# Attention and FFN block on 8 cores: the last stage's work reordered, the residual kept in the x buffer

### What is the reference?

```python
def _layernorm(x, axis=-1, eps=1e-5):
    m = jnp.mean(x, axis=axis, keepdims=True)
    v = jnp.var(x, axis=axis, keepdims=True)
    return (x - m) / jnp.sqrt(v + eps)
...
def reference(...):   # x: (8, 2048, 2048); 16 heads of 128; one batch element per core
    def _L0_attn_ref(x, W_Q, W_K, W_V, W_O, b_Q, b_K, b_V, b_O):
...
        q = jnp.einsum('bpd,hde->bphe', x, W_Q) + b_Q
        k = jnp.einsum('bpd,hde->bphe', x, W_K) + b_K
        v = jnp.einsum('bpd,hde->bphe', x, W_V) + b_V
        scores = jnp.einsum('bqhe,bkhe->bhqk', q, k) / ATTN_SCALE
...
        attn = jax.nn.softmax(scores, axis=-1)      # causal
        z = jnp.einsum('bkhe,bhqk->bqhe', v, attn)
        out = jnp.einsum('bqhe,hed->bqd', z, W_O) + b_O
        return out
    def _L0_ffn_ref(x, weight, bias):
        def binarize_weight(w):
            alpha = jnp.mean(jnp.abs(w), axis=tuple(range(1, w.ndim)), keepdims=True)
            bw = jnp.where(w >= 0, 1.0, -1.0) * alpha
            return jax.lax.stop_gradient(bw - w) + w
        return jnp.einsum('bsi,oi->bso', x, binarize_weight(weight)) + bias
    x = x + _layernorm(_L0_attn_ref(_layernorm(x), W_Q, W_K, W_V, W_O, b_Q, b_K, b_V, b_O))
    x = x + _layernorm(_L0_ffn_ref(_layernorm(x), weight, bias))
    return x
```

### What does the change do?

The residual sum `x2` is written into the x buffer `xin[par]` itself, and so the load of x for tile i waits for `gp_x3[i-2]`, its last reader, where it waited for `gp_x2[i-2]`. `ln3` gets two buffers; the second is `v_sb`, unused in this stage. `emit_back` is cut into `emit_back_tr_ffn` (transposes, their copies, FFN matmuls) and `emit_back_tail`. The order of emission becomes front_pe(i), back_tr_ffn(i-1), front_ln2(i), front_chain(i), back_tail(i-1). The first copy of the transposes waits for half of them only, and the matmuls of the first three column blocks wait for the first copy only. A doubled wait of tile 0 is dropped.

```diff
--- before.py
+++ after.py
@@ -710,6 +710,8 @@
     dv_ln3_prev = 0
     out_prev = 0
     xc_t = {}
+    pe_tr3_d = {}
+    ln3v = [ln3, v_sb[:, 0:DM]]
     projb = [psA[:, 0:PSW], psA[:, 512:512 + PSW],
              psB[:, 0:PSW], psB[:, 512:512 + PSW]][:NPS]
     ffnb = [psC[:, 0:PSW], psC[:, 512:512 + PSW],
@@ -719,7 +721,7 @@
     def emit_front_pe(i):
         nonlocal sc_r2_prev
         par = i % 2
-        wait = [("DV", gp_x2[i - 2])] if i - 2 in gp_x2 else \
+        wait = [("DV", gp_x3[i - 2])] if i - 2 in gp_x3 else \
             [("PE", B0_PE), ("DV", B0_DV), ("SC", B0_SC), ("GP", B0_GP),
              (XAs[3], xa_tot[3])]
         xc_t[i] = p.op("sync", lambda e, i=i, par=par: e.dma_start(
@@ -798,53 +800,59 @@
         if i == 0:
             wait += [(FWs[0], fw_tot2[0]), (FWs[1], fw_tot2[1]),
                      ("DV", B_DV)]
-        if i == 0:
-            wait += [(FWs[0], fw_tot[0]), (FWs[1], fw_tot[1]), ("DV", B_DV)]
         p.drain("vector")
         gp_x2[i] = p.op("vector", lambda e, par=par: e.scalar_tensor_tensor(
-            x2, s1, rstd[0][:, 0:1], xin[par], ALU.mult, ALU.add),
+            xin[par], s1, rstd[0][:, 0:1], xin[par], ALU.mult, ALU.add),
             wait=wait, inc="DV")
-        aggr3 = emit_ln_stats(x2, 1, [("DV", gp_x2[i])], war_sc=sc_r3_prev)
+        aggr3 = emit_ln_stats(xin[par], 1, [("DV", gp_x2[i])],
+                              war_sc=sc_r3_prev)
         sc_r3 = emit_rstd(1, aggr3, war_dv=dv_ln3_prev)
         sc_r3_prev = sc_r3
         p.drain("vector")
-        dv_ln3[i] = p.op("vector", lambda e: e.tensor_scalar(
-            ln3, x2, mv2[1][:, 0:1], rstd[1][:, 0:1],
-            ALU.subtract, ALU.mult), wait=[("SC", sc_r3)], inc="DV")
+        w3 = [("SC", sc_r3), ("PE", pe_tr3_d.get(i - 2, 0))]
+        if i == 1:
+            w3.append(("PE", B_PE))
+        dv_ln3[i] = p.op("vector", lambda e, par=par: e.tensor_scalar(
+            ln3v[par], xin[par], mv2[1][:, 0:1], rstd[1][:, 0:1],
+            ALU.subtract, ALU.mult), wait=w3, inc="DV")
         dv_ln3_prev = dv_ln3[i]
 
-    def emit_back(i):
-        nonlocal sc_r4_prev, out_prev
+    def emit_back_tr_ffn(i):
         par = i % 2
         wait = [("DV", dv_ln3[i]),
                 ("SC", sc_s2.get(i - 1, B_SC if i == 0 else 0))]
         if i == 0:
             wait.append(("DV", B_DV))
+        pe_half = 0
         for c in range(NCH):
             w = wait if c == 0 else ()
             buf = psD_bf if c < hn else psE_bf
             cc = c % hn
-            tgt = p.op("tensor", lambda e, c=c, buf=buf, cc=cc: e.transpose(
-                buf[:, cc * 128:(cc + 1) * 128], ln3[:, c * 128:(c + 1) * 128],
-                eye_sb[:]), wait=w, inc="PE" if c == NCH - 1 else None)
+            tgt = p.op("tensor", lambda e, c=c, buf=buf, cc=cc, par=par:
+                       e.transpose(buf[:, cc * 128:(cc + 1) * 128],
+                                   ln3v[par][:, c * 128:(c + 1) * 128],
+                                   eye_sb[:]), wait=w,
+                       inc="PE" if c in (hn - 1, NCH - 1) else None)
+            if c == hn - 1:
+                pe_half = tgt
         pe_tr3 = tgt
-        p.drain("vector")
-        p.op("vector", lambda e: e.tensor_copy(
-            ln3t[:, 0:hn * 128], psD_bf[:, 0:hn * 128]), wait=[("PE", pe_tr3)])
-        p.drain("vector")
+        pe_tr3_d[i] = pe_tr3
+        dv_lo = p.op("vector", lambda e: e.tensor_copy(
+            ln3t[:, 0:hn * 128], psD_bf[:, 0:hn * 128]),
+            wait=[("PE", pe_half)], inc="DV")
         dv_ln3t[i] = p.op("vector", lambda e: e.tensor_copy(
             ln3t[:, hn * 128:NCH * 128], psE_bf[:, 0:(NCH - hn) * 128]),
-            inc="DV") if NCH > hn else p.op(
-            "vector", lambda e: e.tensor_copy(
-                ln3t[:, 0:hn * 128], psD_bf[:, 0:hn * 128]), inc="DV")
+            wait=[("PE", pe_tr3)], inc="DV") if NCH > hn else dv_lo
         for c in range(NCH):
             for s in range(NPS):
                 wait = []
-                if c == 0 and s == 0:
-                    wait = [("DV", dv_ln3t[i]),
-                            ("SC", sc_s2.get(i - 1, B_SC if i == 0 else 0))]
-                    if i == 0:
-                        wait.append(("DV", B_DV))
+                if c == 0:
+                    wait = [("DV", dv_ln3t[i] if s == NPS - 1 else dv_lo)]
+                    if s == 0:
+                        wait.append(
+                            ("SC", sc_s2.get(i - 1, B_SC if i == 0 else 0)))
+                        if i == 0:
+                            wait.append(("DV", B_DV))
                 p.op("tensor", lambda e, c=c, s=s: e.matmul(
                     ffnb[s], ln3t[:, c * 128:(c + 1) * 128],
                     bwt3[:, c, s * 512:s * 512 + PSW],
@@ -854,6 +862,10 @@
                 ffnb[s], oner_sb[:], fb_sb[0:1, s * 512:s * 512 + PSW],
                 start=False, stop=True), inc="PE" if s == NPS - 1 else None)
         pe_ffn[i] = tgt
+
+    def emit_back_tail(i):
+        nonlocal sc_r4_prev, out_prev
+        par = i % 2
         wait = [("PE", pe_ffn[i]), ("DV", dv_ln3[i]),
                 ("DV", dv_x3ts.get(i - 1, 0))]
         if i < 2:
@@ -891,8 +903,8 @@
             x3buf, s2buf, rstd[2][:, 0:1], corr[:, 2:3],
             ALU.mult, ALU.add), wait=wait, inc="DV")
         p.drain("vector")
-        gp_x3[i] = p.op("vector", lambda e: e.tensor_tensor(
-            x3buf, x3buf, x2, ALU.add), inc="DV")
+        gp_x3[i] = p.op("vector", lambda e, par=par: e.tensor_tensor(
+            x3buf, x3buf, xin[par], ALU.add), inc="DV")
         out_prev = p.op("gpsimd", lambda e, i=i: e.dma_start(
             out_h.ap()[i * 128:(i + 1) * 128, :], x3buf),
             wait=[("DV", gp_x3[i])], inc="OUT0", incn=16)
@@ -916,11 +928,14 @@
     for i in range(NT):
         if i >= pre:
             emit_front_pe(i)
+        if i > 0:
+            emit_back_tr_ffn(i - 1)
         emit_front_ln2(i)
+        emit_front_chain(i)
         if i > 0:
-            emit_back(i - 1)
-        emit_front_chain(i)
-    emit_back(NT - 1)
+            emit_back_tail(i - 1)
+    emit_back_tr_ffn(NT - 1)
+    emit_back_tail(NT - 1)
 
     p.op("sync", lambda e: e.nop(),
          wait=[("OUT0", p.cnt("OUT0"))])
```

### What did one profiled run look like?

One profiled execution on the slowest core, in us unless ns is written; L12 is line 12 of the kernel. 1 busy time (PEld: TensorE's weight loads), 2 busy tenths in 40 slices (PEclk: granted clock), 3 DMA queues, 4 the chain that ended last, 5 costly groups with the idle time before them and its releaser, 6 DMA issues.

```text
span 2573.8 us, 27199 instructions; the slowest of 8 cores (2567.9 to 2574.3 us)
## 1 busy us (share of the span) xinstructions
PE 1915.3 (74%) x8336; PEld 820.2 (32%) x8336; DVE 990.7 (38%) x1760; ACT 554.1 (22%) x737; POOL 239.2 (9%) x558
## 2 busy tenths in 40 slices
PE   1557797887887877977878878874358788787873
PEld 1322332332332323323323323332223333333331
DVE  3543233332333332333323333326663443535343
ACT  1224214123033132141240330421001111111110
POOL 1001111111011011011111111110000000000000
PEclk9779898898898998988988989986669898888986
DMA  6231121111221211211204234204321221212110
GB/s 157 100 56 16 22 29 15 21 23 15 27 25 13 30 22 16 29 15 21 29 12 56 26 47 60 42 5 153 112 74 42 82 67 57 82 41 82 41 58 33
DMA packets 178474, 119.32 MB, mean 46 GB/s; under 512 B 168100, under 2 KB 168100, under 8 KB 170148
## 3 DMA queue, kind: packets, MB, share of 16 engines
q0 software_dynamic: 107200, 75.51, 16.9%
q1 hardware_dynamic: 71140, 42.07, 5.9%
HBM read 125.97 MB, written 25.17 MB: 59 GB/s over the span
## 4 chain that ended last, share of the span: by engine, by line
PE 53%; DVE 17%; ACT 11%; issue 9%; DVEq 4%; POOL 4%; DMA 2%; ACTq 1%; POOLq 0%; SPq 0%
PE psA L362 9%; PE psB L362 9%; PE psE L659 7%; ACT ptil L586 5%; PE psC L848 5%; PE psC L362 5%; DVEq L58 4%; DVE st L210 3%; PE psC L622 3%; PE psD L848 2%; PE psE L848 2%; POOL ptil L612 2%; PE psD L362 2%; PE psE L362 2%; DMA c<-x 2%
## 5 line engine op out<-in xcount | busy, mean ns | idle before, releaser
L641 DVE TENSOR_TENSOR ptil<-ptil,c 128x512 bf16<-128x512 bf16 x640 | 220.4, 421 | 479.6 <-ACT c L631 479.6
L362 PE MATMUL psA<-arena_a,wbuf 128*128 128x512 bf16 x1024 | 305.0, 385 | 5.0 <-ACT arena_a L276 3.1
L362 PE MATMUL psB<-arena_a,wbuf 128*128 128x512 bf16 x1024 | 303.6, 383 | 3.2 <-ACT arena_a L276 3.2
L659 PE MATMUL psE<-ptil,v 128*128 128x512 bf16 x640 | 188.4, 390 | 51.6 <-DVE ptil L641 51.6
L622 PE MATMUL psC<-ptil,onem_sb 128*128 128x512 bf16 x640 | 182.5, 399 | 52.1 <-POOL ptil L609 25.1
L586 ACT ACTIVATE ptil<-psA,mbias 128x1024 bf16<-128x1024 f32 x160 | 178.3, 1114 | 183.4 <-PE psE L659 78.1
L848 PE MATMUL psC<-arena_a,c 128*128 128x512 bf16 x512 | 168.4, 413 | 57.0 <-DVE c L835 57.0
L612 POOL TENSOR_TENSOR ptil<-ptil,tri_sb 128x128 bf16<-128x128 bf16 x256 | 108.6, 424 | 890.5 <-ACT ptil L586 890.4
L490 ACT ACTIVATE srow<-srow 1x1 f32<-1x1 f32 x32 | 6.5, 203 | 821.2 <-DVE srow L485 821.2
L586 ACT ACTIVATE ptil<-psB,mbias 128x1024 bf16<-128x1024 f32 x160 | 177.2, 1107 | 0.0
L572 PE MATMUL psA<-qt,kt 128*128 128x512 bf16 x320 | 109.4, 427 | 78.3 <-ACT ptil L586 50.9
(11 more groups left out here) (120 smaller groups left out, 2203.9 us busy)
## 6 DMA issues: line engine op xcount, KB each, us to landing
c<-fw POOLq DMA_DIRECT2D x16, 1024.0 KB, 5.1
ptil<-x SPq DMA_DIRECT2D x16, 1024.0 KB, 6.0
out<-wbuf POOLq DMA_DIRECT2D x16, 1024.0 KB, 4.6
wbuf<-wq POOLq DMA_DIRECT2D x16, 512.0 KB, 6.7
wbuf<-wk POOLq DMA_DIRECT2D x16, 512.0 KB, 6.6
c<-x SPq DMA_DIRECT2D x8, 1024.0 KB, 5.7
wbuf<-wv POOLq DMA_DIRECT2D x16, 512.0 KB, 6.9
zs<-c SPq DMA_DIRECT2D x64, 128.0 KB, 1.9
```

Of the source, the lines that this page charges most:

```text
L362: e.matmul(banks[bidx], wslot[sl][:, c * 128:(c + 1) * 128], ln1t3[:, c, s * SLW:(s + 1) * SLW], start=(c == 0), stop=(c == NCH - 1)),
L641: dv_norm[j] = p.op("vector", lambda e, j=j, g=g: e.tensor_tensor(pslot[j], pslot[j], rbc[g % 2], ALU.mult), wait=wait, inc="DV")
L659: pe_av = p.op("tensor", lambda e, j=j, chunks=chunks: e.matmul(psE[:, 0:GQ], v_sb[:, j * 128:(j + 1) * 128], pslot[j], start=(j == 0), st ...
```

### How fast was the old version?

| What | us |
|---|---|
| median of 3 runs | 2576.53 (2576.03 to 2576.88) |
| the profiled execution's own time | 2575.97 |
| its span on the slowest core (core 7) | 2574.3 |
| spans of the 8 cores | 2567.9 to 2574.3 |
| PE busy | 1915.3 (74%) |
| DVE busy | 990.7 (38%) |
| ACT busy | 554.1 (22%) |
| PE busy, DVE busy from 2300 to 2400 us | 84.92, 37.81 |
| mean granted clock of TensorE from 2300 to 2400 us | 0.90 |

### What was predicted before the run?

TensorE was taken to bound the last stage, at 40.96 us a tile. Fourteen tiles at 15 us more (+210) and 21 less at the end, net +189 to +195, gave about 2768 us, range 2740 to 2800.

### Did it help?

The kernel now needs 7.6% more time.

The kernel after takes 2772.36 us, the one before 2576.15 us in the same session. The ratio is 1.0758 (95% interval 1.0746 to 1.0771): 7.6% slower, inside the predicted range and 4 us from its centre. The times are medians over all executions of a kernel, some of which are slower by several per cent because the cores of one die show a lower granted clock; the ratios are of the others alone. The profiled execution spans 2768.1 us on its slowest core, core 3, against 2574.3 us.

The account below looks back on a forecast made before the run.

Parts of the forecast that it names:

- A prefetch becomes a serial chain: Last stage, ahead of proj(i): tail 10.9 us, issue about 0.5, landing 9.4, perhaps 0.5 more; TensorE idles 21.3 us.
- Period 55.9 us: Last stage, per tile: idle 21.3, proj 16.7, transposes and copies about 3, FFN 14.9; 15 us more than 40.96.
- The end, 21 us less: Last tile: FFN(15) follows FFN(14) without the tail between them, about 19 instead of 40 us.
- The balance: Whole kernel: +210 us over fourteen tiles and -21 at the end, net +189 to +195, about 2768 us.
- The other side, 2442 us if z were not held: Last stage: z read not held by the x load's wait, period 32.8 us; faster by over 0.2% given 0.03.

### Why was the prediction right?

The main cause of the slowdown is that TensorE waits 22.8 us a tile for the read of z, the operand of the next projection (proj). This read stands behind the x load on SyncE's queue, and the change made the x load wait for the last add of the tile two back. That add is the end of the tail, the normalising and adding that follow the FFN, and that FFN stands directly ahead of the projection that needs z. This is shown in three ways. With the two issues swapped and every wait kept, the kernel takes 2422.7 us instead of 2772.4. With only the wait of the x load moved in the kernel before, that one takes 2902.6 us instead of 2575.8. With the load made to wait for the instruction that makes `ln3` (and the residual left out of the output), in the queue order x, then z, the kernel after takes 2422.1 us. In the traces TensorE waits 14 times for z, 22.8 us each, in the kernel after and 23.4 us each with the wait alone moved; in the two fast variants never.

Point by point:

- **A prefetch becomes a serial chain: right.** The prediction said that TensorE would idle for a tail of 10.9 us, an issue of 0.5, a landing of z of 9.4 and 0.5 more for the store beside it, 21.3 us. The trace shows 22.8. Of the missing 1.5 us about 0.8 are the landing, 10.6 to 10.7 us where 9.9 were allowed; 0.3 are the issue, as z goes out 0.8 us after the add and not 0.5. The rest lies between the landing and the first matmul: where z landed after 10.9 us, the matmul began 11.3 us after the issue.
- **Period 55.9 us, one FFN's end to the next: right.** The prediction added this idle stretch, 16.7 us of proj at a clock still low, 3 of transposes and their copies, and 14.9 of FFN. From the first FFN's end to the 15th the period is 787.46 / 14 = 56.25 us, against 574.50 / 14 = 41.04 before. The difference is 15.2 us a tile, or 213 us; predicted was 210. The idle stretch is 1.5 us longer and the other terms take some of it back: transposes and copies take 1.7 us, not 3, and proj 16.4 or 17.7 us in turn, not 16.7, as its granted clock is 0.91 or 0.84.
- **The end, 21 us less: wrong.** The FFN of the last tile, FFN(15), was expected to follow FFN(14) by 19 us, without a tail between them. It follows by 29.60 us, 10.5 less than the 40.08 of before. In the last two calls the tail of tile 14 is emitted ahead of the copies of tile 15 on VectorE, so these wait for the tail: TensorE stands 8.0 us for them, the longest such wait in the stage, and the FFN behind this wait takes 17.8 us and not 14.9. The order of emission was read for the loop and not for its last turn. The trace of the kernel after:

```profile
2720.89 1.01 ACT L883 COPY wbuf<-psC 128x1024 f32<-128x1024 f32 x1 [4.72 <-PE psE L861]
...
2729.26 2.29 DVE L906 TENSOR_TENSOR wbuf<-wbuf,ptil 128x2048 f32<-128x2048 f32 x1
2731.47 0.68 DVE L840 COPY c<-psD 128x1024 bf16<-128x1024 bf16 x1
...
2732.44 1.01 PE L856 MATMUL psC<-arena_a,c 128*128 128x512 bf16 x2 [8.05 <-DVE c L840]
...
2750.49 1.01 ACT L883 COPY wbuf<-psC 128x1024 f32<-128x1024 f32 x1 [23.54 <-PE psE L861]
```

- **What the prediction left out: the start, 8.7 us less.** The first FFN ends at 1933.4 us instead of 1942.1 us. The copies of its transposes no longer stand behind the statistics, so that it starts 5.8 us earlier, and after a wait of 0.7 instead of 6.1 us it takes 2.9 us less. Its first matmul before, and after:

```profile
1923.83 1.01 PE L848 MATMUL psC<-arena_a,c 128*128 128x512 bf16 x2 [6.14 <-DVE c L835]
...
1918.07 0.59 PE L856 MATMUL psC<-arena_a,c 128*128 128x512 bf16 x2 [0.71 <-DVE c L840]
```

- **The balance:** 213 - 10.5 - 8.7 = 194 us, which is the difference of the two spans (2768.1 - 2574.3). The errors at the start and at the end cancel by luck, so the sum hit better than its terms. These terms gave 210 - 21 = 189 us; for the 6 us that the prediction adds on top of it, up to 195, it names no term.
- **The other side, 2442 us if z were not held: right in kind, and too cautious.** The prediction named this as the strongest way to the other side, with a turn of 32.8 us, and held the queue's order against it. The two runs without the stall take 2422 us. Their turn is 31.43 us, as transposes and copies take less than the 3 us allowed.

Most of what the reordering is worth can be seen even under the stall: the moved wait alone costs 327 us, and the whole change 196, so the rest of the change gives back about 130 us. With z read first, and so without the stall, the change gains 153 us against the kernel before. The kernel after was therefore a good change with one wait in the wrong place of a queue.

The Trainium skill, "DMA: Bandwidth & Descriptors", section "Issuing engines are not separate DMA queues", says that issuing from several engines saves only the sequencer's time to initiate a DMA, "which is usually small relative to the DMA itself". For the issue alone this case agrees (0.4 us an issue against 7 to 11 us of landing). But an issuing engine also sits out the waits in front of its issues: with z behind an x load that waits for the last add this costs 350 us here. Whether issuing z from another engine does as well as the swap was not tried.

TensorE runs its projection at 0.84 to 0.91 of full clock after 22.8 idle us and at 1.00 in the turn of 31.43 us without a gap. The Trainium skill, "TensorE: Matmul & The Clock Gate", section "HAM oscillation — how this bites in real kernels", describes such a clock that falls in DMA waits and comes back; the trace agrees, with a granted clock of 0.55 in the stretch that holds the wait. Against the 14.9 us of the same matmuls at 1.00 it costs 1.5 to 2.8 us a tile, about a tenth of the wait ahead of it.

### What carries over to other kernels?

When a change moves the wait of one DMA later, list what stands behind that DMA on the same issuing engine, and who needs it: the cost is there, not at the buffer that was reused. Issue what is needed soonest, or what waits for the earliest event, first. And when a change reorders a pipelined loop, walk its first and last turn separately; here the prediction was off by 8.7 us at the start and by 10.6 us at the end.

### What did the runs show of the hardware?

The same 512 KB read of z landed after quite different times: 6.8 to 7.0 us with x alone ahead of it and the store 14 us away, 9.3 to 9.4 us in the kernel before with the store issued 2.5 us ahead of z, 10.6 to 10.7 us in the kernel after with x, store and z issued within 0.5 us. The distance of the issues isn't all of it: with the same three issues within 0.5 us z took 11.0 to 11.3 us with the wait alone moved, and 12.2 to 12.9 us with z read first in emission, where it costs nothing, as proj asks for it 20 us after the issue. In the kernel after, the three transfers together keep the 16 DMA engines at 9 tenths busy for most of the time until z has landed (2283 to 2296 us, 2.6 MB). The runs differ in more than the distance of the issues, so this is an observation and not a test of contention.
